# Conditional RMSNorm, GEGLU and ternary down projection: a shifted order of weight preparation in the opening block, six landing places for down weights, and later or weaker waits of input loads

**Trace summary.** One profiled execution on the slowest core, in us unless ns is written; L12 is line 12 of the kernel. 1 busy time (PEld: TensorE's weight loads), 2 busy tenths in 40 slices (PEclk: granted clock), 3 DMA queues, 4 the chain that ended last, 5 costly groups with the idle time before them and its releaser, 6 DMA issues.

```text
span 821.7 us, 15616 instructions
## 1 busy us (share of the span) xinstructions
PE 754.6 (92%) x6142; PEld 611.7 (74%) x6142; DVE 558.9 (68%) x1097; ACT 347.3 (42%) x681; POOL 97.7 (12%) x150
## 2 busy tenths in 40 slices
PE   4997865788988799999999999999999999999998
PEld 2876654666865588878886888778887888688863
DVE  5566666584584687767775778577776777467747
ACT  4664646442232354325441553245433444133424
POOL 0223242237742000000000000000000000000000
PEclk9999987898999899999999999999999999999999
DMA  7767337626663554443444343424344333344302
GB/s 271 241 190 245 119 116 254 226 81 187 193 174 104 177 160 132 130 136 127 125 131 158 97 152 121 161 85 157 123 138 129 101 106 123 117 128 135 116 26 77
DMA packets 43705, 118.59 MB, mean 144 GB/s; under 512 B 4976, under 2 KB 4976, under 8 KB 42480
## 3 DMA queue, kind: packets, MB, share of 16 engines
q1 hardware_dynamic: 43632, 117.59, 44.4%
HBM read 100.80 MB, written 16.78 MB: 143 GB/s over the span
## 4 chain that ended last, share of the span: by engine, by line
PE 67%; DVE 12%; issue 7%; ACT 6%; DMA 5%; POOL 3%; SPq 0%; DVEq 0%; ACTq 0%
PE ps_v L479 13%; PE ps_v L480 13%; PE ps_v L481 13%; PE ps_y L574 11%; PE ps_g L479 5%; PE ps_g L481 5%; PE ps_g L480 5%; DMA res<-in_down_t_dram 3%; DVE h L991 2%; DVE h L1026 2%; ACT w_hi L727 1%; ACT g L678 1%; ACT w_hi L713 1%; DVE h_max L1004 1%; POOL res L840 1%
## 5 line engine op out<-in xcount | busy, mean ns | idle before, releaser
L479 PE MATMUL ps_v<-x_hi,w_hi 128*128 128x256 f16 x1236 | 342.7, 277 | 12.1 <-ACT p L663 7.5
L480 PE MATMUL ps_v<-x_lo,w_hi 128*128 128x256 f16 x1236 | 342.4, 277 | 0.0
L481 PE MATMUL ps_v<-x_hi,w_lo 128*128 128x256 f16 x1236 | 342.2, 277 | 0.0
L479 PE MATMUL ps_g<-x_hi,w_hi 128*128 128x256 f16 x600 | 167.1, 278 | 20.5 <-ACT g L671 18.2
L480 PE MATMUL ps_g<-x_lo,w_hi 128*128 128x256 f16 x600 | 167.0, 278 | 0.0
L481 PE MATMUL ps_g<-x_hi,w_lo 128*128 128x256 f16 x600 | 166.9, 278 | 0.0
L479 PEld LDWEIGHTS ps_v<-x_hi,w_hi 128*128 128x128 f16 x1236 | 122.9, 99 | 33.8 <-ACT p L663 8.6
L660 ACT COPY ps_g<-ps_v 128x256 f32<-128x256 f32 x106 | 37.9, 357 | 259.6 <-PE ps_v L481 259.6
L480 PEld LDWEIGHTS ps_v<-x_lo,w_hi 128*128 128x128 f16 x1236 | 122.9, 99 | 17.8
L481 PEld LDWEIGHTS ps_v<-x_hi,w_lo 128*128 128x128 f16 x1236 | 122.9, 99 | 16.1
L979 DVE TENSOR_TENSOR ps_v<-ps_v,p 128x256 f32<-128x256 f32 x106 | 45.6, 430 | 121.2 <-PE ps_v L481 121.2
(11 more groups left out here) (99 smaller groups left out, 582.4 us busy)
## 6 DMA issues: line engine op xcount, KB each, us to landing
w_lo<-w_lo_dram SPq DMA_DIRECT2D x106, 448.0 KB, 3.3
q<-in_up_t_dram SPq DMA_DIRECT2D x16, 512.0 KB, 5.7
xt<-in_x_cols_dram SPq DMA_DIRECT2D x8, 1024.0 KB, 5.7
sums<-in_up_t_dram SPq DMA_DIRECT2D x16, 512.0 KB, 4.5
xs<-in_x_rows_dram SPq DMA_DIRECT2D x28, 256.0 KB, 3.9
res<-in_x_rows_dram SPq DMA_DIRECT2D x26, 256.0 KB, 3.5
out_dram<-res SPq DMA_DIRECT2D x26, 256.0 KB, 2.9
w_lo_dram<-w_lo SPq DMA_DIRECT2D x24, 256.0 KB, 5.6
```

The costliest lines, as they stand in the source:

```text
L479: pe.matmul(to, w_hi[:, wh:wh + P], hi, start=start and kt == 0, stop=False, skip_group_check=True)
L480: pe.matmul(to, w_hi[:, wh:wh + P], lo, start=False, stop=False, skip_group_check=True)
L481: last = pe.matmul(to, w_lo[:, wl:wl + P], hi, start=False, stop=(kt == 1), skip_group_check=True)
```

**Starting point.**

| | before |
|---|---|
| median time of three runs | 823.3 us |
| the profiled execution's own time | 823.47 us |
| its span in the trace | 821.7 us |
| TensorE matmul (PE) busy | 754.6 us (92%) |
| TensorE weight load (PEld) busy | 611.7 us (74%) |
| VectorE (DVE) busy | 558.9 us (68%) |
| ScalarE (ACT) busy | 347.3 us (42%) |
| GpSimd (POOL) busy | 97.7 us (12%) |
| mean granted TensorE clock | 0.971 of full speed |
| HBM traffic | 117.6 MB, mean 143 GB/s |

**Task.**

```python
scale = cond @ norm_w.T + 1.0
ms = jnp.mean(x * x, axis=-1, keepdims=True)
h = x * (scale[:, None, :] * jax.lax.rsqrt(ms + 1e-6))
u = h @ up_w.T
val, gate = jnp.split(u, 2, axis=-1)
h = val * gelu(gate)                       # exact gelu
hq = act_quant(h)                          # per row: round(h * 127 / max|h|) / (127 / max|h|)
wq = weight_quant(down_w)                  # clip(round(w / mean|w|), -1, 1) * mean|w|
return hq @ wq.T + x
```

**Change tried.** Four things change. (1) In the opening block the preparation of a weight tile moves one step nearer to its use: at step j ScalarE, GpSimd and VectorE work on the scale, high and low part of tile j+1 (before j+2) and on the bound of tile j+2 (before j+3); ScalarE does gelu ahead of the absolute value, VectorE computes the scale ahead of `hidden` and the low part ahead of `peak_of`; TensorE turns the maximum of tile j+2 at the end of step j instead of in its middle, and a direct step makes the value products ahead of the gate products. (2) The steps of the weight sums (`SUM_AT`) move, and the low part of a sum is made one step after its high part, ahead of the low part of the tile. (3) Down weights land in six places (four of them in the tile `sums`) instead of two; GpSimd makes two passes and ScalarE the last one, two tiles in a step, in steps 21 to 28; loads of down weights start at steps 18 and 21. (4) The loads of x columns for blocks 2 on wait for one fewer low part, the loads of the residual rows are issued one step later, and the rsqrt of block 4 three steps later.

```diff
@@ -81,7 +81,7 @@
 
 
     S_TILES = 10
-    SUM_AT = (3, 5, 7, 9, 11, 13, 14, 15, 18, 20, 28, 30, 31, 33, 34, 35)
+    SUM_AT = (3, 5, 6, 8, 9, 11, 12, 14, 17, 19, 31, 32, 35, 36, 39, 40)
     SUM_EARLY = 8
 
     def in_seven(n):
@@ -148,8 +148,9 @@
         raw = [q[:, k * 4 * TB:(k + 1) * 4 * TB].bitcast(F32) for k in range(RS)]
         junk = [q[:, 12 * TB + k * WJ:12 * TB + (k + 1) * WJ] for k in range(2)]
 
+
         down_sum_raw = [dw[:, k * 2 * WJ:(k + 1) * 2 * WJ].bitcast(F32) for k in range(4)]
-        down_raw = [res[:, k, :] for k in range(2)]
+        down_raw = [res[:, 0, :], res[:, 1, :], *[sums[:, k * D:(k + 1) * D] for k in range(4)]]
 
         xs_first = h[:, 8 * TB:12 * TB]
 
@@ -196,7 +197,7 @@
         up_loaded = [sem(f"up_loaded{k}") for k in range(RS)]
         sum_loaded = [sem("sum_loaded0"), sem("sum_loaded1")]
         down_sum_loaded = [sem(f"down_sum_loaded{k}") for k in range(4)]
-        down_loaded = [sem("down_loaded0"), sem("down_loaded1")]
+        down_loaded = [sem(f"down_loaded{k}") for k in range(6)]
         xt_loaded = sem("xt_loaded")
         xs_first_loaded = sem("xs_first_loaded")
         xs_loaded = [sem("xs_loaded0"), sem("xs_loaded1")]
@@ -272,10 +273,10 @@
             return J // 2 + 1 if c == 1 else (c - 1) * J
 
         def rsqrt_at(c):
-            return {1: 8, 2: 14, 3: J + 12}.get(c, (c - 2) * J + 11)
+            return {1: 8, 2: 14, 3: J + 12, 4: 2 * J + 15}.get(c, (c - 2) * J + 11)
 
         def squares_at(c, i):
-            return {1: 3, 2: 10, 3: J + 8}.get(c, (c - 2) * J + 6) + i
+            return {1: 3, 2: 10, 3: J + 8, 4: 2 * J + 11}.get(c, (c - 2) * J + 6) + i
 
         def xs_tile(c, i):
             return (c - 1) * TT + i
@@ -334,6 +335,8 @@
             def load_sum(k):
                 if k >= 2:
                     sp.wait_ge(ws_ready, k - 1)
+                if k >= S_TILES:
+                    sp.wait_ge(dw_ready, J)
                 sp.dma_start(sums[:, (k % 2) * WS:(k % 2 + 1) * WS], up_t[k]).then_inc(sum_loaded[k % 2], 16)
 
             def store_sum(k):
@@ -359,7 +362,7 @@
 
             def load_xt(c):
                 if c >= 1:
-                    sp.wait_ge(x_lo_ready, made_before(c))
+                    sp.wait_ge(x_lo_ready, made_before(c) - (1 if c >= 2 else 0))
                 sp.dma_start(xt[:].rearrange("p k n -> p (k n)"), x_cols[c]).then_inc(xt_loaded, 16)
 
             def load_xs(c, i):
@@ -385,6 +388,8 @@
                 u = y_tile(c, i)
                 if u >= 2:
                     sp.wait_ge(y_stored[u % 2], 16 * (u // 2))
+                else:
+                    sp.wait_ge(dw_ready, J)
                 sp.dma_start(res[:, u % 2, :], x_rows[c][:, i * D:(i + 1) * D]).then_inc(res_loaded[u % 2], 16)
 
             def store_y(c, i):
@@ -398,9 +403,11 @@
                 sp.dma_start(down_sum_raw[k % 4], down_t[:, k * WJ:(k + 1) * WJ]).then_inc(down_sum_loaded[k % 4], 16)
 
             def load_down(k):
-                if k >= 2:
-                    sp.wait_ge(dw_ready, k - 1)
-                sp.dma_start(down_raw[k % 2], down_t[:, k * D:(k + 1) * D]).then_inc(down_loaded[k % 2], 16)
+                if 2 <= k < 6:
+                    sp.wait_ge(ws_ready, S_TILES)
+                if k >= 6:
+                    sp.wait_ge(dw_ready, k - 5)
+                sp.dma_start(down_raw[k % 6], down_t[:, k * D:(k + 1) * D]).then_inc(down_loaded[k % 6], 16)
 
             sp.dma_start(cond_sb, cond_t).then_inc(consts_loaded, 16)
             sp.dma_start(norm_sb, norm_t).then_inc(consts_loaded, 16)
@@ -422,23 +429,23 @@
                     if 9 <= j < 13:
                         load_down_sum(j - 9)
                 for k in range(J):
-                    if n == max(SUM_AT[k] - 3, 0):
+                    if n == max(SUM_AT[k] - (3 if k < S_TILES else 2), 0):
                         load_sum(k)
-                    if n == SUM_AT[k] + 1:
+                    if n == SUM_AT[k] + 2:
                         store_sum(k)
                 if J - 2 <= n < J + 2:
                     load_down_sum(n - J + 6)
-                if J + 3 <= n < J + 11:
-                    load_down(2 * (n - J - 3))
-                    load_down(2 * (n - J - 3) + 1)
+                for k in range(J):
+                    if n == (J + 2 if k < 2 else J + 5 if k < 6 else J + 3 + k // 2):
+                        load_down(k)
                 if j == 0 and 1 <= b < NB - 1:
                     load_xt(b + 1)
                 for c in range(1, NB):
                     for i in range(TT):
                         if xs_tile(c, i) >= 2 and n == squares_at(c, i) - 1:
                             load_xs(c, i)
-                if b >= 1 and j in (12, 13):
-                    load_res(b - 1, j - 12)
+                if b >= 1 and j in (13, 14):
+                    load_res(b - 1, j - 13)
                 if b >= 2 and j < 4:
                     if j in (1, 2):
                         load_res(b - 2, j + 1)
@@ -488,14 +495,14 @@
                 else:
                     pe.wait_ge(lo_loaded[n % LS], 16 * ((n - J) // LS + 1))
                     pe.wait_ge(a21_kept, 1)
+                if n >= NV:
+                    pe.wait_ge(h_ready, n - NV + 1)
+                product(n, OA21, XB11, ps_v[:, n % NV, :], 0, start=True)
+                product(n, OA21, XB12, ps_v[:, n % NV, :], 1)
                 if n >= NG:
                     pe.wait_ge(g_ready, n - NG + 1)
                 product(n, OA11, XB11, ps_g[:, n % NG, :], 0, start=True)
                 product(n, OA11, XB12, ps_g[:, n % NG, :], 1)
-                if n >= NV:
-                    pe.wait_ge(h_ready, n - NV + 1)
-                product(n, OA21, XB11, ps_v[:, n % NV, :], 0, start=True)
-                product(n, OA21, XB12, ps_v[:, n % NV, :], 1)
 
             def direct_second(n):
                 product(n, OA12, XB21, ps_g[:, n % NG, :], 0)
@@ -567,7 +574,7 @@
                 if i == 0:
                     pe.wait_ge(q_ready, (b + 1) * J)
                     if b == 0:
-                        pe.wait_ge(dw_ready, 2 * ND)
+                        pe.wait_ge(dw_ready, J)
                 if y_tile(b, i) >= 2:
                     pe.wait_ge(y_done, y_tile(b, i) - 1)
                 for j in range(J):
@@ -598,14 +605,14 @@
                 if seven_before:
                     third(n - 1)
                     gates(n - 1)
-                if b == 0 and j + 2 < J:
-                    turn_peak(j + 2)
                 if seven:
                     second(n)
                 if seven_before:
                     fourth(n - 1)
                 if n < NJ and not seven:
                     direct_second(n)
+                if b == 0 and j + 2 < J:
+                    turn_peak(j + 2)
                 if n == NJ:
                     break
                 if n == J + 3:
@@ -734,6 +741,10 @@
                 act.activation(junk[k % 2], down_sum_raw[k % 4], ACT.Abs,
                                accum_out=d_sums[:, k:k + 1]).then_inc(d_summed, 1)
 
+            def low_down(k):
+                act.wait_ge(d_pass, 2 * k + 2)
+                act.activation(dw[:, k * D:(k + 1) * D], down_raw[k % 6], ACT.Copy, bias=-ROUND).then_inc(dw_ready, 1)
+
             square(0, 0)
             square(0, 1)
             weight_bound(0)
@@ -743,22 +754,22 @@
             high(0, XB12)
             high(0, XB21)
             high(0, XB22)
-            weight_high(1)
-            weight_bound(2)
 
             for n in range(NJ + 2):
                 b, j = divmod(n, J)
                 if n < NJ and in_seven(n):
                     copies(n)
+                if b == 0 and n >= 1:
+                    gelu(n - 1)
                 if n >= 2:
                     absolute(n - 2)
-                if 1 <= n < NJ + 1:
+                if 1 <= n < NJ + 1 and b >= 1:
                     gelu(n - 1)
                 if b == 0:
+                    if j + 1 < J:
+                        weight_high(j + 1)
                     if j + 2 < J:
-                        weight_high(j + 2)
-                    if j + 3 < J:
-                        weight_bound(j + 3)
+                        weight_bound(j + 2)
                     if j == 12:
                         high(1, XB11)
                         high(1, XB12)
@@ -792,6 +803,9 @@
                     for i in range(TT):
                         if n == squares_at(c, i):
                             square(c, i)
+                if J + 5 <= n < J + 13:
+                    low_down(2 * (n - J - 5))
+                    low_down(2 * (n - J - 5) + 1)
                 if J - 2 <= n < J + 2:
                     sum_down(2 * (n - J + 2))
                     sum_down(2 * (n - J + 2) + 1)
@@ -835,24 +849,20 @@
                                    ALU.mult).then_inc(w_unscaled, 1)
 
             def quantize_down(k):
-                part = down_raw[k % 2]
-                pool.wait_ge(down_loaded[k % 2], (k // 2 + 1) * 16)
```

(30 more changed lines are left out.)

**After the run.** Change in run time: -4.9%.

The changed kernel took 782.31 us, the median of four runs (781.92 to 783.15), against 822.72 us beside it: 40.4 us less, ratio 0.951 (95% interval 0.949 to 0.953). The profiled execution took 782.7 us.

A forecast was written before the change was run, and what follows sets the result against it. The prediction took TensorE, waiting on a ring of short hand-offs in the first 280 us with no engine full, as the bound. Its terms, 6 + 9 + 4 + 3 - 1 = 21 us, gave 802 us, range 786 to 819.

The forecast's parts named there:

- That the opening 280 us hold the gain: First 280 us: no engine is full and TensorE waits on a ring of short hand-offs; the change acts there.
- The turn of the maximum at the end of a step: Opening 280 us: takes away most of the 8.8 us TensorE waited for GpSimd's clamp; counted at 6 us.
- Gelu first on ScalarE: Opening 280 us: shortens TensorE's 18.2 us of waits for gelu, the longest 9.3 us; counted at 9 us.
- The cause given for the longest wait for gelu: The 9.3 us wait comes from a weight load held behind another wait in the DMA queue, then taking 6.21 us.
- Down weights: Six places and two GpSimd passes take the pass-and-load chain off the path and free later sums; counted at 4 us.
- The returned clock: Shorter stalls return part of TensorE's lost clock, 5.7 us in one stretch from 100 to 130 us; counted at 3 us.
- The charge of 1 us for a lead of one step and for more work on ScalarE: Last down pass on ScalarE and a lead of one step instead of two cost 1 us.
- Slower, as a late load behind a sum stops TensorE at once when the lead is one step: Two stalls of 9.3 us instead of one, less 4 us of down-weight gain, give 829 us; chance of slower 0.13.

**Why the forecast had the direction right and half the size.**

The main cause of the 40.4 us is this: one queue issues every load in the order of its program, and in the kernel before several loads of weight sums and down weights waited in it for results of the same or a later step, with x rows and x columns behind them that ScalarE, and through it TensorE, needed next. Moving the loads of x rows and one load of x columns ahead of the loads of sums, and nothing else, took 823.0 us to 811.2 us, so 11.7 us are shown to be the queue's. That the rest is mostly of this kind is read from the queue's waits: 67.2 us at loads of sums and 37.8 us at loads of down weights, of which 22.5 and 3.4 us are left. A different cause, shorter hand-offs between the engines in block 0, gave 7.5 us when the order of preparation alone was changed.

The three parts of the change that were measured (order of preparation with the first ten sums 18.4 us, last six sums 14.7 us, both added to the kernel before; down weights 10.3 us, taken out of the changed kernel) add to 43.4 us against the 40.4 us of all together. They overlap, or the parts that no run measured alone (the earlier load of x columns, the later residual rows) cost a little; nothing large is missing.

- **That the opening 280 us hold the gain: right.** At the gelu of step 33 the lead was 40.0 us, and at the last gelu it was 40.8 us.
- **The turn of the maximum at the end of a step, counted at 6 us because it would take away most of TensorE's 8.8 us of waits for GpSimd's clamp: wrong.** These waits went from 8.8 to 11.1 us. What the new order took away was the wait for gelu.
- **Gelu first on ScalarE, counted at 9 us of the 18.2 us that TensorE waited for gelu: the wait went, the time did not follow it.** All 18.2 us of such waits were gone with the order of preparation alone, yet that run gained 7.5 us, half of the 15 us counted for the turn and gelu together: other waits took their place. The two terms came near the 18.4 us of the order with the first ten sums only by luck, as the first ten sums had no term. The steps of these sums moved alone, in the old order, cost 3.0 us. The order alone gains until step 12; then TensorE waits 7.1 us for the low part of a weight tile, because the queue stands 16.4 us at a sum. The moved sums gain only in the new order, which makes their low part ahead of the tile's own.
- **The cause given for the longest wait for gelu, 9.3 us in step 13: the wrong load.** The forecast blamed a weight load of 6.21 us, which went out at 101.9 us, one step too early. The stall ended with the gelu of step 13, at 129.0 us, for which ScalarE first had to square x rows; these had gone out at 122.3 us behind a sum and took 5.5 us. It was right that a wait in the queue was behind it, and wrong that the order on ScalarE would remove it.
- **The last six weight sums, moved two to five steps later, not in the forecast's sum at all: the term that failed most, 14.7 us.** The list of TensorE's waits that gave the 18.2 us also had 11.7 us of waits in front of the transpose of the row maxima, 7.8 us of them once, in step 33. That was the load of x columns, which went out behind the last load of a sum, where the queue stood 17.5 us; with the last six sums later this wait is gone. The forecast had a place for sums only as something that faster down weights would free, and left the row unused.
- **Down weights, counted at 4 us: too small by more than half.** With two landing places and three passes on GpSimd again the changed kernel took 792.6 us, 10.3 us more; with six places and three GpSimd passes it took 783.2 us. The forecast priced the chain of pass and load (0.62 us and 3.34 us, again and again) by itself. What cost time, as the waits show it, was what stood behind it: with two places the queue waited 35.7 us for GpSimd, and ScalarE 13.2 us for x rows behind those loads.
- **The returned clock, counted at 3 us: too small.** The mean granted clock leaves 0.029 of 821.7 us before, 23.8 us, and 0.009 of 780.9 us after, 7.0 us: 16.8 us less, an upper bound, as TensorE was partly idle at the 1.2 GHz level. An estimate from the same traces: 194 matmuls ran in stretches at that level before and 65 after, and they follow one another after 0.21 us there and after 0.11 us at 2.4 GHz, so some 13 us came back. Around each slow stretch of the kernel before the engine had been waiting, the longest time between 1.4 and 9.3 us. From 160 us on it stays fed in the changed kernel and the clock stays at 2.4 GHz. This gain is no part beside the others: each stall removed brought its share, and the parts measured above contain it.
- **The charge of 1 us for a lead of one step and for more work on ScalarE: the right size, but the lead is not free.** The changed kernel waits once, 2.0 us, for the low part of a weight tile, which the kernel before never does; with the order of preparation alone that wait was 7.1 us. Moving the last pass between GpSimd and ScalarE made 0.9 us, within the spread.
- **Slower, as a late load behind a sum stops TensorE at once when the lead is one step: did not come, but the mechanism is real.** It is the wait of 7.1 us with the order alone, and the sums moved with the order took it down to 2.1 us. In the old order the moved first ten sums did the like: the queue waited 51.7 us from 40 to 100 us, and the kernel took 826.0 us.

Open: which of the moved work shortened the wait of step 28, and so most of the 4.9 us that the later last six sums gained in steps 24 to 30.

**What to carry to other kernels.**

Where one queue issues all loads, read its own waits, and for each wait note which step makes the result and which loads stand behind it: a load that waits for a result of the same or a later step is priced by what stands behind it, not by its own length. A long wait can be free: from 40 to 100 us the queue of the changed kernel waits 42.0 us at loads of sums, and that kernel has gained 9.2 us by step 12. And a wait of an engine that goes away is not yet time gained: 18.2 us of waits for gelu went with the new order alone, for a gain of 7.5 us. Reordering the issues alone tests this with a few lines. Take each costly row of the waits of the limiting engine and say which hunk of the diff touches it; a list of step numbers is a schedule, and can be worth more than the code that was rewritten. Parts of such a schedule need not add: here an early list that costs 3 us alone completes a new order worth 7.5 us to 18.4 us.

**What the runs showed of the hardware.**

A DMA that waits holds the whole issuing queue. Nothing was issued from 244.9 to 262.5 us in the kernel before, while the DMA engines' share from 250 to 260 us was 0.01. The page DMA: Bandwidth & Descriptors of the Trainium skill, section Anatomy of one DMA — SWDGE (gpsimd) path, says that DMA engines do not wait on semaphores and that the wait happens on the issuing sequencer; the trace agrees for SyncE's queue, with that 17.5 us gap.

TensorE's clock fell after short stalls, too. The mean grant was 0.83 from 230 to 240 us in the kernel before, where the engine had waited 3.5 us for gelu, and in the changed kernel, which has no such wait there, it was 1.00 from 160 us on.
